# The attention stage's TensorE order and result banks, and TensorE's expert cycles written as a loop

## The chip, the cores and the metric

The kernel runs on one core of one Trainium2 chip. The metric is device time in microseconds (us), as a median over executions. Before the change it is 2863.99 us over three runs (2862.59 to 2865.1).

## The reference, cut to what matters

A batch of 64 images and texts is embedded, fused and put through one attention block and one block of 16 experts. The part that the change touches is the attention block (linear and causal: running sums over the 274 rows of each element) and the expert block that follows it:

```python
h = concat(image_tokens(x), text_encoder(x_txt))          # 64 x 274 x 192
# attention: q, k, v, gate from the layer-normed rows
q, k = elu(ln(h) @ Wq) + 1, elu(ln(h) @ Wk) + 1            # 4 heads of 64
S, z = running sums over rows of k v^T and of k
out  = (q S) / max(q . z, 1e-6)
h    = h + (out @ Wo) * sigmoid(ln(h) @ Wg)
# experts: top-1 of 16 for each row, at most 64 rows of an element to an expert
h    = h + (ln(h) + router_prob * expert(norm(ln(h))))     # 192 -> 768 -> 192
```

## The kernel before, in words

The program has three stages, one after the other: the text encoder with the image embedding, the attention stage (`fusion_phase`), and the expert stage (`moe_phase`). Each engine runs its own instruction stream; semaphores join them. Everything is fp32 but the small counting matmuls.

**The attention stage** takes 68 turns, written out without a loop. In turn `i` each engine works on several batch elements at once, at different steps: element `i` is normalised and transposed (flag `a`), element `i-1` gets its queries, keys, values and gate (`b1`), element `i-2` its attention and output projection (`b2`), element `i-3` its second normalisation and router logits (`c`), and element `i-4` its counts (`d`). An element's 274 rows are cut into three chunks of 99, 98 and 77.

TensorE's order in a turn before the change is: `queries_keys` (four products: queries from the first 128 channels over the full height of the array, queries from the last 64 channels in the two 64-row halves, keys from the last 64, keys from the first 128), `counts` (bf16), two transposes of the text rows, `attend` (64-row halves), `states`, `values_gate`, the transposes `turned(rt)` of the routed rows, `numerators`, the router logits, `turned(ln)` (the transposes of the next element's rows), the transposes of the attention's output `o`, `keys_turned`, and last the output projection (line 1087, called y here).

The eight accumulator banks are named B[0] to B[7]; B[3] to B[6] are the four that hold queries and keys, then scores, then values and gate, then numerators. Line 1087 writes its result into B[2] and B[1], the banks that also take the transposes of `o`. ScalarE (ACT) copies B[1] to `oT` (line 884), VectorE (DVE) copies B[2] to `oT` (line 1225), and the projection waits for both. On ACT the two copies of `xT` (lines 880 and 881) stand ahead of the copy of `oT`. DVE turns the projection into the new `h` (lines 1247 to 1252) and signals `h2_ready`; TensorE waits for that before the text transposes (line 1041), since these write B[1].

In `queries_keys` ACT reads the four banks one after the other, each with an Exp and a Relu (lines 847 and 848), as each product signals `qk_done`; the signal `qk_read` that follows lets `attend` write the bank again.

**The expert stage** works through 153 tiles of 128 rows. TensorE's cycle for tile `t` is `up(t+1)` (lines 1439, 1445), two transposes `turn_x(t+2)` (lines 1427, 1428), and `down(t)` (line 1459), whose weights are picked by an expert number that TensorE's sequencer loads (line 1450). Before, TensorE's 151 cycles are written out one by one, while VectorE, ScalarE and GpSimd run the same stage as loops. Weight tiles, row tiles and results are in rings.

Of the kernel before, what the change touches and what calls it, by code (L numbers as in the profile page):

```python
# [10 lines left out]
ALU = mybir.AluOpType  # L11
# [8 lines left out]
D = 192  # L20
# [586 lines left out]
def fusion_phase(nc, io, out, txt, txt_aff, ident, image_dram, rows_dram, table_dram, run, wo_low, expert_i, offs_i, sems):  # L607


    with ExitStack() as ctx:  # L610
# [220 lines left out]
        def _(act):  # L831
            act.wait_ge(made, MADE)

            def turn(i, p4, a, b1, b2, c, d):
# [32 lines left out]
                if c:  # L867
                    act.wait_ge(nT_turned, i - 2)
                    act.activation(nT[:, 0, 0:SEQ], B[1][:, 0:SEQ], ACT.Copy)
                    act.activation(nT[0:D1, 1, 0:SEQ], B[2][0:D1, 0:SEQ], ACT.Copy).then_inc(nT_ready, 1)  # L870
                if a:
# [5 lines left out]
                    mm.then_inc(ln1, 1)  # L877
                if a:
# [3 lines left out]
                if b2:  # L882
                    act.wait_ge(oT_turned, i - 1)
                    act.activation(oT[:, 0, 0:SEQ], B[1][:, 0:SEQ], ACT.Copy).then_inc(oT_ready, 1)  # L884
                if b1:
                    act.wait_ge(kt_turned, i)
                    act.activation(kt[:], B[0][0:CH, :].rearrange("p (c n) -> p c n", c=2), ACT.Copy).then_inc(kt_ready, 1)
# [6 lines left out]
        def _(pe):  # L894
# [50 lines left out]
            def queries_keys(m, p2, attended):  # L945

# [4 lines left out]

                def low(w, bank, c, start):
                    return pe.matmul(B[bank][:, 0:SEQ], w[:, 0, 128 * c:128 * c + 128], xT[:, p2, 0, 0:SEQ],
                                     start=start, stop=not start, skip_group_check=True)

                def high(w, bank, c, start):
                    rows = slice(D1 * c, D1 * c + D1)
                    return pe.matmul(B[bank][:, 0:SEQ], w[rows, 1, 128 * c:128 * c + 128], xT[rows, p2, 1, 0:SEQ],  # L958
                                     start=start, stop=not start, skip_group_check=True)

                for c in range(2):
                    low(wq, 3 + c, c, True)
                for c in range(2):
                    high(wq, 3 + c, c, False).then_inc(qk_done, 1)
                for c in range(2):
                    high(wk, 5 + c, c, True)
                for c in range(2):
                    low(wk, 5 + c, c, False).then_inc(qk_done, 1)
# [62 lines left out]
            def turn(i, p4, a, b1, b2, c, d):  # L1031
                p2 = p4 % 2
                q2 = 1 - p2
                if b1:
                    queries_keys(i - 1, q2, attended=b2)
                if d:
                    counts(i - 4)
                if a:
                    pe.wait_ge(tx_made, i + 1)
                    if c:  # L1040
# [588 lines left out]
```

## Time and profile before

| | |
|---|---|
| median of 3 runs | 2863.99 us |
| profiled execution | 2862.59 us, span of its instructions 2860.8 us (1.8 us around it) |
| granted TensorE clock over the span | 0.972 of full speed |
| busy: TensorE (matmul) | 2646.1 us, 92% of the span, 31036 records |
| busy: TensorE (weight load) | 2289.5 us, 80% |
| busy: VectorE, ScalarE, GpSimd | 59%, 37%, 50% |

An fp32 matmul shows as two records of the matmul engine, each with a weight load of its own. Matmul ends are modelled, and a matmul starts before the one ahead of it has ended, so the useful number is the distance from start to start. In the tables PE is TensorE's matmul side, PEld its weight loads, PEldq its sequencer.

### The profile page before, as it was taken

Reading aid. Unit: us, or ns where it says so; the run is one execution under the profiler, and the core shown is the slowest. Engines: PE = TensorE matmul, PEld = TensorE weight load, DVE = VectorE, ACT = ScalarE, POOL = GpSimd, SP = SyncE. Lnnn points to the kernel's source line nnn. Section 1 sums busy time; section 2 is a strip of 40 time slices with the busy share of each in tenths; the row PEclk is TensorE's granted clock in tenths of the full one; section 3 lists DMA queues with packets and bytes.
Section 4 is the critical chain, followed back from the end, with each engine's and each line's share of the span. In section 5 each row is a group of like instructions: output and inputs, shape, how many; then the busy total and the mean of one; then the engine's idle time right before and its main releaser. Section 6 shows DMA issues by size and latency. Waiting matters only on the chain. (4 is left out here: it accounts for less than half of the span.)

```text
span 2860.8 us, 83467 instructions
## 1 busy us (share of the span) xinstructions
PE 2646.1 (92%) x31036; PEld 2289.5 (80%) x31036; DVE 1682.1 (59%) x4767; ACT 1066.1 (37%) x2855; POOL 1417.4 (50%) x2080
## 2 busy tenths in 40 slices
PE   7998887888884999999999999999948999999998
PEld 7997776577743888888888888888837999999998
DVE  2105886688862777877777877777742333333332
ACT  1115554455533444445444445444401111111111
POOL 4402343043312666676666676666753444444443
PEclk9999999999987999999999999999959999999999
DMA  7980000000001111111111111111126556655563
GB/s 225 263 249 10 0 0 1 1 1 0 0 1 40 35 46 46 54 51 49 51 54 54 54 49 44 41 46 46 42 68 216 193 192 193 197 195 195 194 193 102
DMA packets 152255, 249.63 MB, mean 87 GB/s; under 512 B 47419, under 2 KB 111944, under 8 KB 152002
## 3 DMA queue, kind: packets, MB, share of 16 engines
q1 hardware_dynamic: 90290, 101.62, 12.5%
q10 hardware_dynamic: 35360, 99.89, 10.9%
q0 software_dynamic: 26352, 44.60, 4.5%
q8 instruction: 176, 2.88, 0.5%
q14 instruction: 77, 0.63, 0.2%
HBM read 185.06 MB, written 65.69 MB: 88 GB/s over the span
## 5 line engine op out<-in xcount | busy, mean ns | idle before, releaser
L1360 POOL DMA_INDIRECT out<-m_ob,m_ids x153 | 158.4, 1036 | 352.7 <-DVE m_ob L1497 347.6
L1393 ACT ACTIVATE m_hidT<-m_u 128x384 f32<-128x384 f32 x153 | 75.0, 490 | 484.2 <-PE m_u L1445 484.2
L1485 DVE TENSOR_SCALAR m_hidT<-m_u 128x384 f32<-128x384 f32 x153 | 85.3, 557 | 276.3 <-PE m_u L1445 276.3
L1439 PE MATMUL m_u<-m_xa,m_wi 128*128 128x128 f32 x1836 | 231.1, 276 | 0.9 <-ACT m_xa L1397 0.5
L1439 PEld LDWEIGHTS m_u<-m_xa,m_wi 128*128 128x128 f32 x1836 | 225.9, 193 | 1.5 <-issue 1.5
L813 POOL DMA_INDIRECT expert_table<-f_tid_i,f_slot x192 | 193.5, 1008 | 58.4 <-issue 53.2
L976 PE MATMUL f_quad<-f_wv,f_xT 128*99 128x256 f32 (+1 forms) x768 | 196.7, 391 | 0.0
L538 DVE TENSOR_REDUCE t_top<-t_scores 77x12 f32<-77x924 f32 x128 | 139.0, 1086 | 93.9 <-PE t_scores L420 93.9
L799 POOL TENSOR_TENSOR f_rs<-f_ve,f_minus_half 99x3 f32<-99x3 f32 x64 | 55.2, 863 | 278.0 <-DVE f_ve L1188 278.0
L1497 DVE SCALAR_TENSOR_TENSOR m_ob<-m_y,m_rows 128x192 f32<-128x192 f32 x153 | 63.9, 418 | 208.2 <-PE m_y L1459 208.2
L1459 PE MATMUL m_y<-g_wo_low,m_hidT 128*128 x918 | 176.0, 328 | 10.1 <-DMA m_wo_high<-in_wo 9.4
L822 POOL TENSOR_SCALAR f_ob<-f_rt 99x192 f32<-99x192 f32 x192 | 174.5, 919 | 17.9 <-DVE f_rt L1243 15.5
L1352 POOL DMA_INDIRECT m_rows<-token_rows,m_ids x153 | 155.0, 1013 | 54.1 <-issue 50.2
L1459 PE MATMUL m_y<-m_wo_high,m_hidT 128*128 x918 | 174.6, 327 | 0.0
L847 ACT ACTIVATE f_e<-f_quad 128x274 f32<-128x274 f32 x256 | 107.8, 421 | 162.2 <-PE f_quad L958 162.1
L547 DVE RECIPROCAL t_inv<-t_k_bank 128x77 f32<-128x77 f32 (+1 forms) x128 | 112.5, 879 | 87.1 <-PE t_k_bank L439 86.6
L1459 PEld LDWEIGHTS m_y<-g_wo_low,m_hidT 128*128 128x128 f32 x918 | 146.4, 191 | 10.8 <-issue 10.7
L1459 PEld LDWEIGHTS m_y<-m_wo_high,m_hidT 128*128 128x128 f32 x918 | 153.9, 191 | 0.0
L1087 PE MATMUL f_bank<-f_wo,f_oT 128*99 128x192 f32 x768 | 141.6, 335 | 11.9 <-ACT f_oT L884 11.0
L1014 PE MATMUL f_quad<-f_va,f_at 128*99 128x65 f32 x1536 | 150.0, 255 | 0.0
L976 PE MATMUL f_quad<-f_wg,f_xT 128*99 128x192 f32 (+1 forms) x768 | 146.6, 331 | 0.1
L540 DVE TENSOR_TENSOR t_lowered<-t_scores,t_top 77x924 f32<-77x924 f32 x128 | 142.9, 1117 | 4.4
(252 smaller groups left out, 6997.6 us busy)
## 6 DMA issues: line engine op xcount, KB each, us to landing
m_wi<-in_wi ACTq DMA_DIRECT2D x153, 576.0 KB
t_patches<-in_patches SPq DMA_DIRECT2D x49, 768.0 KB, 5.1
token_rows<-f_rt SPq DMA_DIRECT2D x64, 150.0 KB
token_rows<-f_rt SPq DMA_DIRECT2D x64, 148.5 KB
image_rows<-t_image ACTq DMA_DIRECT2D x49, 192.0 KB, 5.1
f_image<-image_rows SPq DMA_DIRECT2D x128, 73.5 KB
token_rows<-f_rt SPq DMA_DIRECT2D x64, 116.7 KB
out<-f_ob SPq DMA_DIRECT2D x64, 74.2 KB
```

The lines of the kernel that those rows point to most:

```text
L538: dve.tensor_reduce(out=top[:, par, :, :], in_=s, axis=AX.X, op=ALU.max).then_inc(topped, 1)
L540: dve.tensor_tensor(lowered[:, par, :, :, :], s, top[:, par, :, :].unsqueeze(3).to_broadcast(wide), ALU.subtract).then_inc(lower_done, 1)
L547: dve.reciprocal(inv[:, par:1 + 2 * par, :], d_ps[:, par:1 + 2 * par, :]).then_inc(inverted, 1)
L813: pool.indirect_dma_start(out=table_dram, out_offset=bass.IndirectOffsetOnAxis(ap=slot[rows, p2, n:n + 1], axis=0), in_=tid_i[rows, p2, n: ...
L822: mm = pool.tensor_scalar(ob[:, q, n, :], rt[:, q, n, 0:D], rt[:, q, n, 2 * D:2 * D + 1], None, ALU.mult)
L976: return pe.matmul(B[3 + bank][0:CH, col:col + width], xT[rows, p2, level, C_OFF[cc]:C_OFF[cc] + CH], w[rows, level, :], start=start, stop ...
L1014: mm = pe.matmul(to(n, g, r), at[:, 2 * g + r, C_OFF[n]:C_OFF[n] + CH], va[:, p2, n, 2 * g + r, :], start=False, stop=True, skip_group_che ...
L1087: mm = pe.matmul(bank[0:CH, col:col + D], oT[:, k, C_OFF[n]:C_OFF[n] + CH], wo[:, k, :], start=(k == 0), stop=(k == 1))
L1352: pool.indirect_dma_start(out=g[:, p, :], out_offset=None, in_=rows_dram, in_offset=bass.IndirectOffsetOnAxis(ap=idt[:, p:p + 1], axis=0), ...
L1360: pool.indirect_dma_start(out=out.rearrange("b t n -> (b t) n"), out_offset=bass.IndirectOffsetOnAxis(ap=idt[:, p:p + 1], axis=0), in_=ob[ ...
L1439: pe.matmul(ps_u[f // HC][:, c * TILE:(c + 1) * TILE], wi[:, w, f * 128:(f + 1) * 128], xa[:], start=(c == 0), stop=False, skip_group_chec ...
L1459: mm = pe.matmul(ps_y[:, 0:D], hidT[:, par, f, :], wo[:, ds(e, 1), f % HC, :].rearrange("p e n -> p (e n)"), start=(f == 0), stop=(f == FC ...
```

## The change

In the attention stage:

- `queries_keys` takes the key products in the order 128 channels, then 64 (before: 64, then 128), and waits for `h2_ready` ahead of the key product that goes to B[6]. The wait for `h2_ready` ahead of the text transposes goes.
- `keys_turned` moves from the end of the turn to the place ahead of `numerators`. ACT's copy of its result (line 887) moves up with it.
- The transposes of `o` come ahead of `turned(ln)`. ACT's and VectorE's copies of `oT` move ahead of those of `xT`.
- The projection writes B[0] and B[6], and waits for `kt_ready` (B[0]) and `xT_hi` (B[6]).

In the expert stage TensorE's 151 cycles become 18 written out, a loop of 7 turns with 18 cycles each, and 7 written out.

```diff
 # ScalarE, a turn
                     act.activation(nT[0:D1, 1, 0:SEQ], B[2][0:D1, 0:SEQ], ACT.Copy).then_inc(nT_ready, 1)
+                if b1:
+                    act.wait_ge(kt_turned, i)
+                    act.activation(kt[:], B[0][0:CH, :].rearrange("p (c n) -> p c n", c=2), ACT.Copy).then_inc(kt_ready, 1)
...
                     mm.then_inc(ln1, 1)
+                if b2:
+                    act.wait_ge(oT_turned, i - 1)
+                    act.activation(oT[:, 0, 0:SEQ], B[1][:, 0:SEQ], ACT.Copy).then_inc(oT_ready, 1)
                 if a:
                     act.wait_ge(xT_turned, i + 1)
...
-                if b2:
-                    act.wait_ge(oT_turned, i - 1)
-                    act.activation(oT[:, 0, 0:SEQ], B[1][:, 0:SEQ], ACT.Copy).then_inc(oT_ready, 1)
-                if b1:
-                    act.wait_ge(kt_turned, i)
-                    act.activation(kt[:], B[0][0:CH, :].rearrange("p (c n) -> p c n", c=2), ACT.Copy).then_inc(kt_ready, 1)
...
 # TensorE, queries_keys
-                for c in range(2):
-                    low(wq, 3 + c, c, True)
-                for c in range(2):
-                    high(wq, 3 + c, c, False).then_inc(qk_done, 1)
-                for c in range(2):
-                    high(wk, 5 + c, c, True)
-                for c in range(2):
-                    low(wk, 5 + c, c, False).then_inc(qk_done, 1)
+                for w, first in ((wq, 0), (wk, 2)):
+                    for c in range(2):
+                        if first + c == 3 and finished:
+                            pe.wait_ge(h2_ready, m - 1)
+                        pe.matmul(B[3 + first + c][:, 0:SEQ], w[:, 0, 128 * c:128 * c + 128], xT[:, p2, 0, 0:SEQ],
+                                  start=True, stop=False, skip_group_check=True)
+                    for c in range(2):
+                        rows = slice(D1 * c, D1 * c + D1)
+                        pe.matmul(B[3 + first + c][:, 0:SEQ], w[rows, 1, 128 * c:128 * c + 128], xT[rows, p2, 1, 0:SEQ],
+                                  start=False, stop=True, skip_group_check=True).then_inc(qk_done, 1)
...
 # TensorE, a turn
                 if a:
                     pe.wait_ge(tx_made, i + 1)
-                    if c:
-                        pe.wait_ge(h2_ready, i - 2)
...
+                if b1:
+                    keys_turned(i - 1, q2)
                 if b2:
                     numerators(i - 2, p2, projected=b1)
...
-                if a:
-                    pe.wait_ge(ln1, i + 1)
-                    if b1:
-                        pe.wait_ge(vg_ready, 4 * i)
-                    turned(ln, B[5], B[6]).then_inc(xT_turned, 1)
...
                     mm.then_inc(oT_turned, 1)
-                if b1:
-                    keys_turned(i - 1, q2)
+                if a:
+                    pe.wait_ge(ln1, i + 1)
+                    if b1:
+                        pe.wait_ge(vg_ready, 4 * i)
+                    turned(ln, B[5], B[6]).then_inc(xT_turned, 1)
                 if b2:
                     pe.wait_ge(oT_ready, i - 1)
                     pe.wait_ge(oT_high, i - 1)
                     for n in range(NC_):
-                        bank, col = (B[2], n * D) if n < 2 else (B[1], 0)
+                        bank, col = (B[0], n * D) if n < 2 else (B[6], 0)
+                        if n == 0 and b1:
+                            pe.wait_ge(kt_ready, i)
+                        if n == 2 and a:
+                            pe.wait_ge(xT_hi, i + 1)
...
 # VectorE, a turn: the copy of oT moves ahead of the copy of xT, and the gate reads B[0] and B[6]
...
 # TensorE, the expert stage
-            for t in range(TILES - 2):
-                cycle(t, t // 18, t % 18)
+            for k in range(18):
+                cycle(k, 0, k)
+            with pe.Fori(1, 8) as j:
+                for k in range(18):
+                    cycle(18 * j + k, j, k)
+            for t in range(144, TILES - 2):
+                cycle(t, 8, t - 144)
```

## Rows read from the trace of the kernel before

**Rows 1.** Two stages: length, busy PE, PEld, DVE, ACT, POOL (instructions), clock, DMA share, GB/s.

```profile
881.00:2046.00 1165.00, 1138.48 (x11335) 954.84 (x11335) 900.52 (x3226) 564.07 (x1622) 769.00 (x966) 0.99 0.17 47
...
2163.00:2861.00 698.00, 689.00 (x5760) 651.94 (x5759) 219.02 (x604) 115.37 (x301) 307.33 (x300) 0.99 0.57 183
```

**Rows 2.** Waits over the whole span: us in total, times, longest.

```profile
PEld f_bank L1087 <- ACT f_oT L884: 24.8, 64, 0.9
...
PEld f_quad L958 <- issue: 23.8, 64, 0.7
...
PE f_bank L1087 <- ACT f_oT L884: 11.0, 61, 0.4
```

**Rows 3.** Timeline of TensorE, one turn's start: start, us, instructions, idle before.

```profile
1518.77 2.19 PE L1087 MATMUL f_bank<-f_wo,f_oT 128*99 128x192 f32 x12 [0.17 <-ACT f_oT L884]
1520.79 1.09 PE L953 MATMUL f_quad<-f_xT,f_wq 128*128 128x274 f32 x4
1521.81 0.73 PE L958 MATMUL f_quad<-f_xT,f_wq 64*128 64x274 f32 x4
1522.37 0.63 PE L958 MATMUL f_quad<-f_xT,f_wk 64*128 64x274 f32 x4
1522.93 1.19 PE L953 MATMUL f_quad<-f_xT,f_wk 128*128 128x274 f32 x4
1523.96 0.17 PE L1024 MATMUL f_bank<-f_hot,f_tri 99*99 99x16 bf16 x1
...
1524.62 1.33 PE L916 MATMUL f_quad<-f_qk 64*99 64x99 f32 x24
```

**Rows 4.** One of the full-height query records: duration in ns, least, median, most.

```profile
L953 PE MATMUL f_quad<-f_xT,f_wq x4: 394/394/395, 1520.8 to 1521.5; 128*128 128x274 f32 x4
```

**Rows 5.** Weight load in the same turn, where the array's height changes.

```profile
1521.80 0.30 PEld L958 LDWEIGHTS f_quad<-f_xT,f_wq 64*128 64x128 f32 x4 [0.36 <-issue]
```

**Rows 6.** Timeline of ScalarE and VectorE in the same turn's start.

```profile
1521.84 0.78 DVE L1252 SCALAR_TENSOR_TENSOR f_h<-f_gated,f_h 99x576 f32<-99x576 f32 x1
...
1522.57 0.40 ACT L847 ACTIVATE f_e<-f_quad 128x274 f32<-128x274 f32 x1 [2.53 <-PE f_quad L958]
...
1523.70 0.43 ACT L847 ACTIVATE f_e<-f_quad 128x274 f32<-128x274 f32 x1
...
1524.55 0.46 ACT L848 ACTIVATE f_r<-f_quad 128x274 f32<-128x274 f32 x1
```

**Rows 7.** Timeline of the same turn's end, all engines.

```profile
1534.32 1.21 PE L1061 MATMUL f_bank<-f_wr,f_nT 128*99 128x64 f32 x12
...
1534.99 0.96 DVE L1218 TENSOR_TENSOR f_o<-f_quad,f_rden 99x768 f32<-99x768 f32 x1
...
1535.37 0.25 PE L902 MATMUL f_quad<-g_ident,f_ln 99*128 99x99 f32 x1
...
1535.79 0.23 PE L903 MATMUL f_quad<-g_ident,f_ln 77*64 77x77 f32 x1
...
1536.00 0.71 PE L1075 MATMUL f_bank<-g_ident,f_o 99*128 99x99 f32 x6
...
1536.55 0.62 PE L928 MATMUL f_bank<-g_ident,f_qk 128*99 128x128 f32 x4
...
1536.75 0.44 DVE L1225 COPY f_oT<-f_bank 128x274 f32<-128x274 f32 x1 [0.25 <-PE f_bank L1075]
1536.87 0.40 ACT L884 ACTIVATE f_oT<-f_bank 128x274 f32<-128x274 f32 x1
...
1537.34 1.85 PE L1087 MATMUL f_bank<-f_wo,f_oT 128*99 128x192 f32 x10 [0.17 <-ACT f_oT L884]
```

**Rows 8.** TensorE's sequencer in the expert stage: ns of one, least, median, most.

```profile
L1436 PEldq EVENT_SEMAPHORE  x152: 51/839/1132, 2149.7 to 2843.8; - x152
```

**Rows 9.** The branch of TensorE's loops in the text stage, the same way.

```profile
L181 PEldq COMPARE_BRANCH  x28: 76/208/236, 261.3 to 785.0; - x28
```

**Rows 10.** Instruction fetches over the span: packets, MB, share of 16 engines.

```profile
q8 instruction: 176, 2.88, 0.5%
```

More of the change, by code:

```diff
@@ L943, in states, with queries_keys @@
                 mm.then_inc(st_done, 1)
-            def queries_keys(m, p2, attended):
+            def queries_keys(m, p2, attended, finished):
                 pe.wait_ge(xT_lo, m + 1)
@@ L950, in queries_keys @@
                     pe.wait_ge(vg_ready, 4 * m)
[L952 to L959, printed above, removed]
-                for c in range(2):
-                    low(wq, 3 + c, c, True)
-                for c in range(2):
-                    high(wq, 3 + c, c, False).then_inc(qk_done, 1)
-                for c in range(2):
-                    high(wk, 5 + c, c, True)
-                for c in range(2):
-                    low(wk, 5 + c, c, False).then_inc(qk_done, 1)
+                for w, first in ((wq, 0), (wk, 2)):
[8 more added lines that the diff above has]
+                                  start=False, stop=True, skip_group_check=True).then_inc(qk_done, 1)
             def values_gate(m, p2, attended):
@@ L1034, in turn @@
                 if b1:
-                    queries_keys(i - 1, q2, attended=b2)
+                    queries_keys(i - 1, q2, attended=b2, finished=c)
                 if d:
@@ L1044, in turn @@
                 if b2:
+                    if c and not b1:
+                        pe.wait_ge(h2_ready, i - 2)
                     attend(i - 2, p2, projected=b1)
@@ L1219, in turn @@
                                       rden[:].unsqueeze(3).to_broadcast([CH, 2, 2 * NC_, AD]), ALU.mult).then_inc(o_ready, 1)
+                if b2:
+                    dve.wait_ge(oT_turned, i - 1)
+                    dve.tensor_copy(oT[:, 1, 0:SEQ], B[2][:, 0:SEQ]).then_inc(oT_high, 1)
                 if a:
@@ L1222, in turn @@
                     dve.tensor_copy(xT[:, p2, 0, 0:SEQ], B[5][:, 0:SEQ]).then_inc(xT_lo, 1)
-                if b2:
-                    dve.wait_ge(oT_turned, i - 1)
-                    dve.tensor_copy(oT[:, 1, 0:SEQ], B[2][:, 0:SEQ]).then_inc(oT_high, 1)
                 if c:
@@ L1247, in turn @@
                     dve.scalar_tensor_tensor(out=gated[:, 0:2, :], in0=th[:, p2, 0:2, :], scalar=1.0,
-                                             in1=B[2][0:CH, 0:2 * D].rearrange("p (c n) -> p c n", c=2), op0=ALU.add, op1=ALU.mult)
-                    ch.step(dve.scalar_tensor_tensor(out=gated[:, 2, :], in0=th[:, p2, 2, :], scalar=1.0, in1=B[1][0:CH, 0:D],
+                                             in1=B[0][0:CH, 0:2 * D].rearrange("p (c n) -> p c n", c=2), op0=ALU.add, op1=ALU.mult)
+                    ch.step(dve.scalar_tensor_tensor(out=gated[:, 2, :], in0=th[:, p2, 2, :], scalar=1.0, in1=B[6][0:CH, 0:D],
                                                      op0=ALU.add, op1=ALU.mult))
```

## Prediction

> **What bounds the kernel now.** I read the stages first, then who waits for whom, then one turn of the attention stage and one cycle of the expert stage in the timeline.
>
> The change touches two stages, and in both TensorE is the bound: 1138.48 of the attention stage's 1165.00 us and 689.00 of the expert stage's 698.00 us are matmul time, at a granted clock of 0.99, while VectorE has 900.52 us and 219.02 us of work there [rows 1]. So every stall or slower step that the change puts into TensorE's stream is paid in full, and what it takes off another engine pays nothing by itself.
>
> Who waits for whom shows what is left to win. The one wait of TensorE that comes back in each turn is that of the output projection for ScalarE's copy of `oT`: 11.0 us over 61 turns, and 24.8 us on the weight-load side, which starts to count earlier, since a weight load that can't be taken ahead is idle before the matmul is. Beside it stand 23.8 us that the weight loads of line 958 stood still for no semaphore, 64 times [rows 2]. The first is what moving the transposes of `o` aims at. The second is a price of the order of the products itself, and the change alters that order.
>
> A turn lasts 18.57 us: the projection starts at 1518.77 and again at 1537.34 [rows 3, 7].
>
> **The change, part by part.** All of this is for one turn; a full turn occurs some 62 times (61 waits are counted at line 1087 [rows 2]).
>
> *Order of the key products.* Four full-height records start at 1520.79, the next group at 1521.81, the next at 1522.37, the next at 1522.93, the counts at 1523.96: 1.02, 0.56, 0.56 and 1.03 us, 3.17 together [rows 3]. The pace inside a group comes from its length less one record: the first group is 1.09 long and one of its records 0.394 [rows 4], so the last of four starts 0.70 after the first, a pace of 0.23; four would be 0.92 without a change of height. Records of 64 rows run in pairs, one in each half: 0.46 for four at the same pace. So the full-height groups are 0.10 and 0.11 over their pace and the half-height groups 0.10 and 0.10. The array's height changes twice here, and each change costs 0.20: 0.10 on the way out, 0.10 on the way in. The weight load shows why: ahead of line 958 it stands idle for 0.36 us with no semaphore to wait for, then starts with its matmul [rows 5], where otherwise a load runs ahead under the matmul before it. In the old order the two half-height groups stand side by side and share one way in and one way out. In the new order (full, half, full, half, then the counts over 99 rows) there are four changes. Worked through: 1.02, then 0.46 + 0.20 = 0.66, then 0.92 + 0.20 = 1.12, then 0.66, together 3.46, and the first count without a load taken ahead some 0.07 more (a guess between nothing and the 0.10 of the other entries). 3.53 against 3.17: **+0.36**, bounds +0.29 and +0.40.
>
> The Trainium skill, page "TensorEngine Tiling (Array Packing)", section Key Properties, says that changing the tiling mode drains TensorE. It speaks against the change, and the trace agrees where the height changes: the idle 0.36 us of the weight load. The page gives the rule and the rows give the price; by an order that cost nothing to change, this term would be zero and the stage some 22 us shorter than I forecast.
>
> *ScalarE's reading of the four banks.* ScalarE starts 0.03 after the modelled end of the query group (1521.81 + 0.73 = 1522.54, Exp at 1522.57) and needs until 1523.70 for two banks; the last Relu ends at 1525.01 [rows 3, 6]. Before, the keys' first bank was complete two records ahead of the end, so ScalarE went on without a gap. After, both key banks are complete only with the last half-height pair. By the groups above the last half-height group starts at 1520.79 + 1.02 + 0.66 + 1.12 = 1523.59, its second pair 0.33 later at 1523.92 and ends 0.39 after that, at 1524.31. ScalarE's third bank so starts at about 1524.35 in place of 1523.70, and its fourth ends 1.31 later (as 1523.70 to 1525.01 before), at 1525.66; the signal reaches TensorE at about 1525.71. `attend` needs that bank with its 15th record of 24. It starts at 1524.98 in place of 1524.62, and by its length (1.33 with a tail of 0.25 for the last record) has a pace of 0.047, so the 15th is due 0.66 later, at 1525.64, and its weight load some 0.1 before: held by 0.07 to 0.17, **+0.10**, bounds nothing and 0.20. Behind it in TensorE's queue stand `states` and `values_gate`; VectorE's masks wait for `attend` and move with it.
>
> *The wait for `h2_ready`.* It moves from the text transposes (1524.4) to the second key product. The key products start at 1520.79 + 1.02 + 0.66 = 1522.47, and the second of them two records later, 0.33 + 0.23, at 1523.03, its load 0.23 ahead, at 1522.80; the last step of `h` on VectorE ends at 1521.84 + 0.78 = 1522.62 [rows 6]. With 0.05 for the signal there is 0.13 in hand, so nothing; with that cover gone it would cost what `h` is late, and the text transposes and `attend` behind it would be late by the same.
>
> *The end of the turn.* Before: the logits give way at 1535.37 to the six transposes of the next rows, at 0.08 each (1535.37 to 1535.79), done for the next by 1535.86. `o` is ready at 1534.99 + 0.96 = 1535.95, so its transposes start at 1536.00: 0.14 lost. They take 0.55. The four key transposes follow at 1536.55, at a pace of 0.11 (four and a tail of 0.27 make the 0.62), and would let the projection start at 1537.00. It starts at 1537.34, behind the copy of `oT` on ScalarE, 1536.87 + 0.40: 0.34 lost. Together 0.48 [rows 7].
>
> After: the key transposes are gone from here, and the transposes of `o` come straight behind the logits, at 1535.37 on the same scale. But `o` hangs on the numerators through three VectorE steps and isn't ready before 1535.95, since the numerators stand as far ahead of the logits as they did. TensorE so stands 0.63, until 1536.00. The moved transposes of `xT` don't cover this wait any more; they cover the next one. The copy of `oT` starts at 1536.75, released by the transposes (VectorE sat idle 0.25 for them), and ends at 1537.19. ScalarE, now free of the `xT` copies, ends at about 1537.15. With 0.05 for the signal the projection starts at 1537.24 to 1537.30, while TensorE is done with `o` and the six others at 1536.00 + 0.55 + 0.49 = 1537.04: 0.20 to 0.26 lost. Together 0.83 to 0.89 against 0.48: **+0.37**, bounds +0.30 and +0.50. The stall goes from the projection to the transposes of `o` and grows.
>
> *What costs nothing.* The four key transposes cost their 0.45 in the new place too. ScalarE's copy of them falls into the time in which it waits for the normalisation. The projection's last third waits for `xT_hi`: two ScalarE copies behind that of `oT`, 0.40 each as line 884, done about 0.9 after the projection starts, where it needs 1.3 for its first eight records (2.02 for twelve, 1518.77 to 1520.79) [rows 3]. The new banks hold nothing that is read at that time.
>
> The attention stage: 0.36 + 0.10 + 0.37 = 0.83 a turn, times 62: **+51 us**; with all low bounds 0.59 and 37 us, with all high ones 1.10 and 68 us.
>
> *TensorE's expert loop.* 126 of 151 cycles move into a loop of 7 turns. The work of the array is the same. The sequencer has to form thresholds and an address from a register. Once in a cycle it stands at line 1436, with a median of 0.839 us in a cycle of 4.5 us [rows 1, 8]; what is added before that point is covered. The address of the expert number lies behind it, on the way to the weight loads of `down`. The nearest row for the loop itself is the text stage's branch, 0.208 us [rows 9], which fits under the 0.839. Not shown is a loop of this length (18 cycles) on TensorE. Bounds: nothing, if all is covered; at the other end one register step of up to 0.15 us too many in 126 cycles, 19 us, plus 6 jumps back whose code has to come in again. A fetch of 16 KB costs 0.5% of 16 engines' 2860.8 us over 176 packets, 1.3 us [rows 10], so 8 us at one each. I take **+5 us**, near the low end, since the row of line 1436 is the nearest.
>
> The Trainium skill, page "Runtime: NRT & Kernel Launch", section Instruction fetch mechanics, says that a taken branch whose target isn't held stalls for a fetch. No row of this stage shows it before the change.
>
> The sum: the profiled execution took 2862.6 us (2860.8 and 1.8 around it); with 51 and 5 it takes 2918.6. The median of the runs is 1.4 us above this execution; I say **2920 us**.
>
> **The rivals.**
>
> 1. *The order costs nothing.* The half-height loads are held for another reason, and the new order pays no more than the old one. The 0.36 us without a semaphore speaks against it. Then 0.47 a turn stay, 29 us: 2898 with the loop.
> 2. *Faster: the waits at the turn's end go.* If `o` were ready when the logits end, both waits would shrink to the projection's 0.22, a gain of 0.26 a turn, and if the order of products cost nothing, the stage gained 16 us: 2848. It decides at the point where VectorE's three steps fit under the twelve logit records (1.05 us). By [rows 7] they end 0.58 past them, and the change moves nothing ahead there.
> 3. *The loop is the larger part.* The sequencer becomes late in each cycle, or the code comes in again with each jump: 27 us in place of 5, 2942. The fetch rule of the Trainium skill's page named above would be one half of this; the 8 us are worked out from a row. For it: the register steps of `down` lie behind the last wait. Against it: 0.839 us of slack [rows 8].
> 4. *No change.* The stalls replace each other and the loop is free: 2864. It needs both end-of-turn waits and the heights to come out even.
>
> **How the numbers follow.** The forecast (both terms in the attention stage, a cheap loop) 0.72, rival 1 0.08, rival 3 0.11, rival 2 0.05, rival 4 0.04. Faster by over 0.2% (5.7 us, about what a measurement of this kernel can tell from no change): 0.05; within it 0.04; slower 0.91. The range for 8 in 10 goes from 2894 (rival 1 with a free loop, or all low bounds less a little) to 2948 (all high bounds with half the loop's, or rival 3 with some more a turn).
>
> **What would show each step.** In the profile after: the turn 19.3 to 19.4 in place of 18.57; two idle weight loads of about 0.36 more in the key products; a wait of the transposes of `o` for VectorE in each turn, some 0.4 to 0.6 us by the page's count, and that of the projection still there but shorter; a ScalarE gap ahead of its third bank; the expert cycle still 4.53. The prediction is wrong if the weight loads are taken ahead across the change of height, if `o` is ready sooner, or if the expert cycle grows.

## The result, and the profile after

| | before | after |
|---|---|---|
| median of 4 runs each, us | 2863.29 (2862.21 to 2865.10) | 2916.77 (2915.04 to 2917.25) |
| ratio, 95% interval | | 1.0185 (1.0168 to 1.0203) |
| span of the profiled execution, us | 2860.8 | 2914.5 |
| turn of the attention stage, us (median of the distances between the starts of two projections) | 18.57 | 19.37 |
| expert cycle, us | 4.53 | 4.53 |

The change makes the kernel slower by 1.85%. Of the 53.7 us between the two spans, 49.0 lie between the first and the last projection (1174.1 us before, 1223.1 after), 3.7 ahead of the first (0.95 of them at the end of the text stage, which the change does not touch; the rest, in the start-up turns, I did not follow up) and 1.0 behind the last, in the expert stage.

The two stages of after, with the columns of [rows 1]: the attention stage is 52 us longer with the same work, and TensorE is busy for 96% of it (98% before); the expert stage keeps its 5760 matmuls and its length.

```profile
881.00:2098.00 1217.00, 1166.85 (x11350) 955.59 (x11351) 910.02 (x3228) 573.08 (x1623) 749.34 (x973) 0.99 0.16 45
2215.00:2914.00 699.00, 690.77 (x5760) 653.69 (x5760) 219.10 (x604) 115.65 (x301) 308.06 (x300) 0.99 0.56 182
```

TensorE's waits after, to be held against [rows 2]. Three lines wait for nothing the profile names, and together they stand for four idle weight loads a turn: line 958 128 times, line 954 64 times, and the counts 61 times. Before there were two a turn: line 958 64 times [rows 2], and line 953, on the way back to full height, 64 times, in this row of the kernel before:

```profile
PEld f_quad L953 <- issue: 23.4, 64, 0.6
```

In the waits after, the weight loads' wait for `oT` (now line 1082) is down from 24.8 to 17.6 us, and the matmuls have a new one of 30.6 us for `o`; their wait for `oT`, 11.0 us before, is 0.6 us.

```profile
PE f_bank L1063 <- DVE f_o L1213: 30.6, 63, 1.6
...
PEld f_quad L958 <- issue: 47.3, 128, 0.7
...
PEld f_quad L954 <- issue: 23.8, 64, 0.7
PEld f_bank L1015 <- issue: 22.1, 61, 0.4
...
PEld f_bank L1082 <- ACT f_oT L883: 17.6, 64, 0.9
```

A turn's start after (timeline; answers to [rows 3, 5, 6]). From the first product the groups start 1.02, 1.68, 2.80 and 3.46 us later. Each change of array height has its idle 0.36 us at the weight load. ScalarE finishes its second bank at 1573.25 and waits 0.51 us for the third.

```profile
1570.20 1.09 PE L954 MATMUL f_quad<-f_xT,f_wq 128*128 128x274 f32 x4
1571.22 0.73 PE L958 MATMUL f_quad<-f_xT,f_wq 64*128 64x274 f32 x4
1571.88 1.19 PE L954 MATMUL f_quad<-f_xT,f_wk 128*128 128x274 f32 x4
1573.00 0.73 PE L958 MATMUL f_quad<-f_xT,f_wk 64*128 64x274 f32 x4
1573.66 0.21 PE L1015 MATMUL f_bank<-f_hot,f_tri 99*99 99x16 bf16 x1
...
1574.37 1.47 PE L916 MATMUL f_quad<-f_qk 64*99 64x99 f32 x24
...
1571.88 0.76 PEld L954 LDWEIGHTS f_quad<-f_xT,f_wk 128*128 128x128 f32 x4 [0.36 <-issue]
1573.00 0.30 PEld L958 LDWEIGHTS f_quad<-f_xT,f_wk 64*128 64x128 f32 x4 [0.36 <-issue]
1573.66 0.12 PEld L1015 LDWEIGHTS f_bank<-f_hot,f_tri 99*99 99x99 bf16 x1 [0.36 <-issue]
...
1573.76 0.40 ACT L847 ACTIVATE f_e<-f_quad 128x274 f32<-128x274 f32 x1 [0.51 <-PE f_quad L958]
```

The same turn but one's end (timeline; answers to [rows 7]). The router's products give way at 1585.65; the transposes of `o` wait until 1586.28, those of `ln` follow, and the projection starts at 1587.57, 2.97 us after the router's first product (3.02 before).

```profile
1584.60 1.21 PE L1054 MATMUL f_bank<-f_wr,f_nT 128*99 128x64 f32 x12
...
1585.27 0.96 DVE L1213 TENSOR_TENSOR f_o<-f_quad,f_rden 99x768 f32<-99x768 f32 x1
...
1586.28 0.70 PE L1063 MATMUL f_bank<-g_ident,f_o 99*128 99x99 f32 x6 [0.47 <-DVE f_o L1213]
...
1587.02 0.44 DVE L1217 COPY f_oT<-f_bank 128x274 f32<-128x274 f32 x1 [0.80 <-PE f_bank L1063]
...
1587.57 0.86 PE L1082 MATMUL f_bank<-f_wo,f_oT 128*99 128x192 f32 x4
```

The branch of TensorE's new loop, and the instruction fetches over the span; columns as in [rows 9, 10]. The seven branches take as long as those of the text stage, and there are fewer fetches than before.

```profile
L1469 PEldq COMPARE_BRANCH  x7: 83/215/218, 2376.4 to 2865.4; - x7
```

```profile
q8 instruction: 139, 2.28, 0.4%
```

### The profile page after: what moved, and what is told of

Its sections match the earlier page's. It is cut to its first block and busy times, and to the rows that moved or that the text cites. A ratio compares the mean times of both kernels' runs of the same rounds, so it can differ in the third digit from the quotient of the medians.

```text
span 2914.5 us, 83626 instructions
## 1 busy us (share of the span) xinstructions
PE 2676.4 (92%) x31036; PEld 2291.7 (79%) x31037; DVE 1690.8 (58%) x4767; ACT 1075.5 (37%) x2855; POOL 1397.2 (48%) x2080
## 5 line engine op out<-in xcount | busy, mean ns | idle before, releaser
L822 POOL TENSOR_SCALAR f_ob<-f_rt 99x192 f32<-99x192 f32 x192 | 155.6, 820 | 90.5 <-DVE f_rt L1238 90.4
L1454 PEld LDWEIGHTS m_y<-g_wo_low,m_hidT 128*128 128x128 f32 x918 | 146.4, 191 | 10.7 <-issue 10.6
L1005 PEld LDWEIGHTS f_quad<-f_va,f_at 128*99 128x99 f32 x1536 | 141.1, 169 | 4.4
```

The lines of the kernel that those rows point to most:

```text
L822: mm = pool.tensor_scalar(ob[:, q, n, :], rt[:, q, n, 0:D], rt[:, q, n, 2 * D:2 * D + 1], None, ALU.mult)
L1005: mm = pe.matmul(to(n, g, r), at[:, 2 * g + r, C_OFF[n]:C_OFF[n] + CH], va[:, p2, n, 2 * g + r, :], start=False, stop=True, skip_group_che ...
L1454: mm = pe.matmul(ps_y[:, 0:D], hidT[:, par, f, :], wo[:, ds(e, 1), f % HC, :].rearrange("p e n -> p (e n)"), start=(f == 0), stop=(f == FC ...
```

## The experiments

All ratios are to the kernel before, measured on the same chip in the same rounds. The table has the median stretches of a turn on TensorE, from the first matmul of one group to the first of the next, in us; its last four columns are the first four runs below that change the attention stage.

| stretch | before | after | order alone | order undone | keys in wait | ln first |
|---|---|---|---|---|---|---|
| projection | 2.02 | 2.00 | 2.02 | 2.00 | 2.00 | 2.00 |
| query and key products | 3.17 | 3.46 | 3.46 | 3.17 | 3.46 | 3.46 |
| counts, text transposes | 0.66 | 0.70 | 0.70 | 0.66 | 0.70 | 0.70 |
| attend | 1.26 | 1.40 | 1.40 | 1.26 | 1.40 | 1.40 |
| states, values and gate, numerators | 7.75 | 7.75 | 7.75 | 7.75 | 7.75 | 7.75 |
| transposes of the routed rows, and of the keys where they stand there, up to the numerators | 0.69 | 1.08 | 0.69 | 1.08 | 0.69 | 1.08 |
| router's first product to the projection | 3.02 | 2.97 | 3.02 | 2.97 | 2.97 | 2.97 |
| turn | 18.57 | 19.37 | 19.04 | 18.90 | 18.98 | 19.37 |

**The loop undone.**

```diff
-            for k in range(18):
-                cycle(k, 0, k)
-            with pe.Fori(1, 8) as j:
...
+            for t in range(TILES - 2):
+                cycle(t, t // 18, t % 18)
```

> The changed kernel with TensorE's expert cycles written out again, 160 times, as they were; all else as changed. Theory (the loop costs nothing: its seven branches of 0.22 us end while the next weight load waits for work anyway, and no expert cycle after the change is longer than 4.53 us): the same as the changed kernel, 2914 to 2919 us. Rival (the loop costs what the prediction took, 5 us, or up to its bound of 27): 2912 down to 2890 us.

Measured: 2915.12 us (2913.16 to 2918.39), ratio 1.0185 (1.0171 to 1.0199): the changed kernel's own. (Written out are the 151 cycles of before.) The two intervals alone would leave room for a few us; the profiles are sharper: from the start of the last projection to the end it is 763.9 us with the loop, 764.1 without it, and 762.9 in the kernel before. The loop costs nothing that can be measured here; rival 3 of the prediction falls, and with it the 5 us that the sum had for the loop.

**The order alone.**

```diff
-                    queries_keys(i - 1, q2, attended=b2)
+                    queries_keys(i - 1, q2, attended=b2, finished=False)
```

with the changed `queries_keys` in place of the old one.

> The kernel before with only the new order of the query and key products (q low, q high, k low, k high); the old end of turn, old banks, old wait for the finished rows, old expert cycles. Theory: 0.33 us a turn for two more changes of array height in front of attend (products 3.17 to 3.46 us, the first step of the counts 0.03 to 0.07) and 0.14 us by which attend is held because ScalarE gets the key banks later, together 0.47 us in each of 62 turns: 2863 + 29 = 2892 us, and the turn 19.04 us. Rival 1 of the prediction (the order is free): 2863 us. Rival 2 (the hold of attend comes from the moved text transposes or from the end of the turn, not from the order): 2863 + 20 = 2884 us.

Measured: 2892.42 us (2890.79 to 2893.71), ratio 1.0103 (1.0088 to 1.0119), turn 19.04. The order costs 30.2 us, where 29 were expected, and every piece of it (products, counts, hold of `attend`) has the size that it has in the changed kernel. The waits of this kernel show the idle weight loads without any change at the turn's end:

```profile
PEld f_quad L958 <- issue: 47.0, 128, 0.7
...
PEld f_quad L954 <- issue: 23.8, 64, 0.7
PEld f_bank L1015 <- issue: 22.1, 61, 0.4
```

**The order undone.**

```diff
-                    queries_keys(i - 1, q2, attended=b2, finished=c)
+                    queries_keys(i - 1, q2, attended=b2)
...
-                        bank, col = (B[0], n * D) if n < 2 else (B[6], 0)
+                        bank, col = (B[0], n * D) if n < 2 else (B[2], 0)
```

> The changed kernel with the old order of the query and key products; to keep any wait out of the products, the third part of the output projection goes to bank 2 instead of bank 6 and the wait for the finished rows stands ahead of the text transposes again. What is left of the change is its end of turn and its loop. Theory (0.47 us a turn belong to the order, 0.33 to the end of the turn): 2917 - 29 = 2888 us, turn 18.90 us, and the wait ahead of the transposes of o still 0.63 us. Rival (the order is free, all is in the end of turn): 2917 us. If order and end overlap rather than add, this run and the one with the order alone together lose less, or more, than the 53 us of the whole change.

Measured: 2884.40 us (2882.27 to 2886.70), ratio 1.0077 (1.0063 to 1.0091), turn 18.90. What is left of the change costs 22.2 us; with the 30.2 of the order alone that makes 52.4 of the 53.5 us of the whole. The two parts add up, so each can be looked at alone.

**The key transposes in the wait.**

```diff
-                if b1:
-                    keys_turned(i - 1, q2)
                 if b2:
                     numerators(i - 2, p2, projected=b1)
...
+                if b1:
+                    keys_turned(i - 1, q2)
                 if b2:
...
                     pe.wait_ge(o_ready, i - 1)
```

> The changed kernel with the four key transposes (and ScalarE's copy of them) moved from in front of the numerators to between the router's products and the transposes of o, where TensorE idles 0.63 us in every turn. Theory (the end of the turn loses time because nothing covers VectorE's division): the transposes cost nothing there, 0.39 us leave the place in front of the numerators, the wait shrinks from 0.63 to about 0.2 us, and the turn falls by 0.39 us: 2917 - 24 = 2893 us. Rival 1 (what costs is not the wait but the work, the same 0.45 us wherever it stands): 2917 us. Rival 2 (ScalarE's copy of the keys, 0.60 us, now right ahead of its copy of oT, makes the projection late): the projection's wait grows from 0.2 to 0.5 us or more, 2900 to 2912 us.

Measured: 2888.01 us (2885.97 to 2890.41), ratio 1.0091 (1.0076 to 1.0107), turn 18.98: 27 us less than the changed kernel (2915.12 us without its loop in the same rounds). By the table the whole 0.39 us in front of the numerators goes, which is 24 us in 62 turns, and the end of the turn stays at 2.97. In the profiles 4.2 us more of the difference lie ahead of the first projection, in a stretch whose length also differs between other runs. The timeline shows why: the key transposes fit into the gap, and `o` is waited for all the same.

```profile
1527.48 1.21 PE L1052 MATMUL f_bank<-f_wr,f_nT 128*99 128x64 f32 x12
...
1528.53 0.63 PE L928 MATMUL f_bank<-g_ident,f_qk 128*99 128x128 f32 x4
1529.16 0.53 PEld L1063 LDWEIGHTS f_bank<-g_ident,f_o 99*128 99x128 f32 x6 [0.21 <-DVE f_o L1213]
...
1530.45 0.86 PE L1082 MATMUL f_bank<-f_wo,f_oT 128*99 128x192 f32 x4
```

**The transposes of ln first.**

```diff
+                if a:
+                    pe.wait_ge(ln1, i + 1)
...
                 if b2:
                     pe.wait_ge(o_ready, i - 1)
...
-                if a:
-                    pe.wait_ge(ln1, i + 1)
```

> The changed kernel with the transposes of ln ahead of those of o again; the key transposes stay in front of the numerators and the copies of oT stay ahead of those of xT. Theory of the chain (from the router's first product to the projection the path is VectorE's division, the transposes of o, the copies of oT: 1.68 + 0.54 + 0.74 us whatever TensorE does in its two gaps, and ln's 0.63 us only moves from the second gap into the first): no change, 2914 to 2919 us; the wait ahead of the transposes of o goes, and that ahead of the projection grows by about as much. Rival, by the prediction's sum (the wait of 0.63 us ahead of the transposes of o is itself what the new end of turn costs, so filling it must give 0.3 us or more a turn): 2898 us or less. Under the theory the end of turn is slower only because the key transposes left a gap in which they were free.

Measured: 2914.21 us (2913.79 to 2916.53), ratio 1.0180 (1.0166 to 1.0194), turn 19.37. Filling the wait of 0.63 us gives nothing: it comes back at the projection. The waits of this kernel say the same as sums; that for `o` is down from 37.5 us on the weight-load side to 10.8, and that for `oT`, which TensorE's matmuls hardly had in the changed kernel (0.6), is 36.7:

```profile
PE f_bank L1082 <- ACT f_oT L883: 36.7, 63, 0.6
...
PEld f_bank L1068 <- DVE f_o L1213: 10.8, 62, 0.6
```

So the path at the end of the turn is VectorE's division, the transposes of `o`, the copies of `oT`, and TensorE's other work there (the transposes of `ln` in this run, the key transposes in the run before) is free as long as it lies in one of the two gaps. The new end of turn loses because the key transposes were taken out of a gap and put where TensorE has none.

**Four full-height products, then four half-height ones.**

```diff
-                for w, first in ((wq, 0), (wk, 2)):
+                for n in range(4):
...
+                    pe.matmul(B[3 + n][:, 0:SEQ], w[:, 0, 128 * c:128 * c + 128], xT[:, p2, 0, 0:SEQ],
+                              start=True, stop=False, skip_group_check=True)
+                for n in range(4):
...
```

> The changed kernel with its query and key products in a third order: four full-height ones (banks 3 to 6), then four half-height ones. Two changes of array height, as before the change, but the first bank is finished about 0.9 us later. Theory (the price is per change of height, and attend is held by ScalarE, which needs 0.8 us for each of the four banks): products and counts back to 3.17 and 0.41 us, attend held about 1.2 us longer than now (1.4 to about 2.6 us), turn 19.37 - 0.33 + 1.2 = 20.2 us, 2917 + 54 = 2971 us. Rival 1 (the extra time of the products is due to the key banks' low halves coming first, not to the number of changes): products 3.46 us still. Rival 2 (attend's 0.14 us is not ScalarE's lateness): attend 1.26 to 1.40 us, 2896 us.

Measured: 2972.16 us (2970.52 to 2973.21), ratio 1.0380 (1.0366 to 1.0394), turn 20.34. The time is the expected one by luck, for another reason: the products took 3.73 us, because the wait for `h2_ready` in front of the fourth product was no longer covered. By the prediction's reckoning it had 0.13 us in hand. Without a wait that product would come 1.38 us behind the first (as in the next run) in place of 2.24; it comes at 1.96, and the wait shows in each turn:

```profile
PE f_quad L954 <- DVE f_h L1248: 24.7, 62, 0.4
```

The same order with the wait out of the way (third part of the projection in bank 2):

> The third order again (four full-height products, then four half-height ones), now with the third part of the output projection in bank 2 and the wait for the finished rows ahead of the text transposes. In the run before, that wait stood in front of the fourth product, earlier in the turn than in the changed kernel, and held it for about 0.56 us, so the products measured 3.73 us and told nothing of the changes of height. Theory (price per change of height; ScalarE's lateness holds attend): products 3.17 us, counts 0.41 us, text transposes and attend together about 2.36 us as in that run (1.65 in the changed kernel), turn 19.37 - 0.33 + 0.70 = 19.74 us, 2940 us. Rival (the products cost 3.46 us because the key banks' low halves come first, whatever the number of changes): turn 20.07 us, 2960 us.

Measured: 2930.88 us (2929.77 to 2936.00), ratio 1.0236 (1.0222 to 1.0250); the profiled execution, from which the stretches come, was the slowest of the five. 2940 us and a turn of 19.74 were expected, the rival had 2960. Products 3.06, counts 0.45, together 3.51 us, where the old order has 3.58 and the new one 3.91; text transposes and `attend` 2.36, turn 19.67. So the price goes with the number of changes of height, not with which half of a bank comes first. `attend` is held by ScalarE: the later the banks are complete, the longer.

```profile
PE f_quad L916 <- ACT f_r L848: 10.7, 63, 0.2
```

**Changes of height in the router's products.** The kernel before with:

```diff
-                            mm = pe.matmul(B[7][0:CH, n * RW:(n + 1) * RW], nT[:, k, C_OFF[n]:C_OFF[n] + CH], wr[:, k, :],
+                            rows = slice(0, (128, D1)[k])
+                            mm = pe.matmul(B[7][0:CH, n * RW:(n + 1) * RW], nT[rows, k, C_OFF[n]:C_OFF[n] + CH], wr[rows, k, :],
```

> The kernel before with the router's three products over the upper 64 values taken at half the array's height (the other half held zeros, so the result is the same): as many matmuls, 12, each with 64 columns, but six changes of array height where there was none. Theory (a pair of changes costs 0.33 us, as the key products show, 0.29 in the products and 0.04 behind them): the router's products grow from 1.05 to about 1.9 to 2.05 us and the turn by 0.9 to 1.0 us, 2863 + 56 to 62 = 2919 to 2925 us; nothing hides it, since the transposes of ln end just when o is ready. Rival (the price belongs to products of 274 columns, whose last columns must drain, and is small for 64): 2863 to 2880 us.

Measured: 2914.05 us (2912.82 to 2915.86), ratio 1.0178 (1.0164 to 1.0192), turn 19.41. Twelve records (six products of two records each), six of them with half of the array's rows in use, take 1.84 us in place of 1.05: 0.79 for three pairs of changes, 0.26 a pair, where the 274-column products have 0.33. The weight load stands idle for only 0.07 us at each of these six changes (1522.67 to 1522.74 at the first one), against 0.36 in the key products, so that idle time is a sign of a change but not its price. The turn grew by 0.84 us and the time by 51, less than the 0.9 to 1.0 and 56 to 62 that were expected. The rest of the turn is a balance: the waits behind it go (0.15), and 0.19 comes at the projection. The group's row of the timeline has the same twelve records as that of [rows 7], 0.70 longer:

```profile
1522.47 1.91 PE L1062 MATMUL f_bank<-f_wr,f_nT 128*99 128x64 f32 x12
```

**A shorter way to the projection**, in the kernel before; a part of its edit:

```diff
-                    mm.then_inc(oT_turned, 1)
+                        mm.then_inc((oT_low, oT_turned)[k], 1)
...
-                    pe.wait_ge(oT_high, i - 1)
-                    for n in range(NC_):
+                    for n, k in ((0, 0), (1, 0), (0, 1), (1, 1), (2, 0), (2, 1)):
+                        if (n, k) == (0, 1):
+                            pe.wait_ge(oT_high, i - 1)
```

> The kernel before with a shorter way to its projection: ScalarE copies the first half of oT as soon as three of the six transposes of o are done, between its two copies of xT, and the projection starts with two parts that need only this half (parts 1 and 2 go to bank 1, part 3 to bank 2). Order, banks, loop otherwise as before. Theory of the chain (before, the projection starts 0.79 us after the first key transpose, of which only about 0.47 are work): the 0.3 us of waiting go, turn 18.57 - 0.3 = 18.27 us, 2863 - 18 = 2845 us, faster than either kernel. Rival 1 (the second half, copied by VectorE until 0.48 us after the last transpose of o, holds the projection's third product): 2850 to 2858 us. Rival 2 (what is gained is waited for at the start of the next turn, where the products need xT, copied 0.4 us later): 2863 us.

Measured: 2862.00 us (2848.21 to 2863.96, 11 runs), ratio 0.9987 (0.9975 to 1.0000). My theory failed as to the time. The 0.33 us did go (0.46 from the first key transpose to the projection, 0.79 before), but the transposes of `ln`, which had come straight behind the router's products, now waited for ScalarE, and the turn stayed at 18.60. The timeline of the engines shows a loop without TensorE. GpSimd gives its rms scale at 1508.49; VectorE has waited 0.84 us for that, and has the next image's statistics at 1512.41; GpSimd's scale of `ln` follows until 1513.89, and ScalarE's `ln` behind it. From there GpSimd works with pauses of at most 0.3 us (base rows, three scatters, output rows, row statistics) until it gives the next rms scale, a turn later. The three legs, 4.0, 1.4 and 13.2 us, make up the turn of 18.60.

```profile
1503.48 1.40 POOL L825 TENSOR_TENSOR f_ob<-f_ob,f_rt 99x576 f32<-99x576 f32 x1
1504.98 1.38 POOL L785 TENSOR_TENSOR f_rs<-f_ve,f_minus_half 99x3 f32<-99x3 f32 x1
...
1507.59 0.90 POOL L794 TENSOR_TENSOR f_rms<-f_ms,f_minus_half 99x3 f32<-99x3 f32 x1
1512.49 0.86 POOL L799 TENSOR_TENSOR f_rs<-f_ve,f_minus_half 99x3 f32<-99x3 f32 x1 [4.00 <-DVE f_ve L1189]
...
1513.69 0.20 POOL L803 TENSOR_TENSOR f_nb<-f_none,f_ms 99x3 f32<-99x3 f32 x1
...
1508.59 1.08 DVE L1165 SCALAR_TENSOR_TENSOR f_rt<-f_ln,f_rms,f_lnw 99x192 f32<-99x192 f32 x3 [0.84 <-DVE f_ln L1156]
...
1515.40 0.30 PE L903 MATMUL f_quad<-g_ident,f_ln 99*128 99x99 f32 x1 [0.29 <-ACT f_ln L876]
```

Two of the eleven executions took 2848.2 and 2849.4 us, near what I had expected; no profile shows one of them, so what let them out of the loop stays open.

**GpSimd's scatters moved.** Each turn issues the scatters of the turn before, between the two chains of row statistics:

```diff
+                if i >= 5:
+                    scatter_ids(i - 1, 1 - p2)
                 if a:
                     pool.wait_ge(var1, i + 1)
...
-                if d:
-                    pool.wait_ge(slots_ready, i - 2)
...
```

> The kernel before with the shorter way to the projection, and with GpSimd's three scatters of token numbers moved: each turn issues those of the turn before, between its two chains of small row statistics, where GpSimd idles 4.0 us, instead of ahead of its output rows. Theory (with the shorter way the turn is set by a loop without TensorE: GpSimd 13.2 us from the ln scale over base rows, scatters and output rows to the next rms scale, then VectorE 3.8 us to the next image's statistics, then 1.4 us on GpSimd, together 18.6 us; 3.6 us taken out of it give TensorE the lead again): turn 18.57 - 0.33 = 18.24 us or a little more, 2842 to 2848 us. Rival 1 (another loop, over VectorE, stands right behind): turn 18.4 us or more, 2853 us or more. Rival 2 (the loop is not GpSimd's but that of the wait for ln's scale alone): 2862 us as without the move.

> The kernel before with only GpSimd's scatters moved. Theory (before, TensorE sets the turn of 18.57 us, with GpSimd's loop about as long right behind): the same, 2859 to 2864 us, at most the two odd turns of 19.3 and 20.1 us fall to the common length (up to 2 us). Rival (GpSimd's loop sets the turn before the change already): 2853 us or less.

Measured: with the shorter way 2856.29 us (2854.99 to 2857.47, 11 runs), ratio 0.9974 (0.9965 to 0.9983), turn 18.41; alone 2879.01 us (2876.63 to 2879.14), ratio 1.0052 (1.0038 to 1.0066), turn 18.71 in the median, with about half of the turns at 18.58 and most others at 18.9. Both theories missed: three scatters fill the gap and hold the scale of `ln`. Alone, TensorE waits for `ln` 27 times, 16.2 us, against four times and 10.6 us before, and its wait for `oT` grows from 11.0 to 15.8 us; that is 10 of the 15 us lost, and the rest was not followed up. In the kernel with the shorter way VectorE's statistics are there at 1508.62, GpSimd takes them up at 1509.17:

```profile
1508.19 0.96 POOL L785 DMA_INDIRECT expert_table<-f_tid_i,f_slot  x1 [0.30 <-issue]
1509.17 0.93 POOL L811 TENSOR_TENSOR f_rs<-f_ve,f_minus_half 99x3 f32<-99x3 f32 x1
...
1508.46 0.16 DVE L1193 TENSOR_TENSOR f_ve<-f_mv,f_eps 99x3 f32<-99x3 f32 x1
```

**One scatter moved, two left.** The same, with `scatter_ids(i, p2, (0, 1))` at the old place and only the third in the gap of the next turn:

> The kernel before with the shorter way to its projection and only one of GpSimd's three scatters in each turn moved into the gap between its two chains of row statistics; the other two stay ahead of the output rows. With all three moved, the turn measured 18.41 us: they filled the gap and held the second chain by 0.55 us (it began at 1509.17 us, VectorE had its input ready at 1508.62), and the transposes of ln waited 0.34 us for it. Theory (each of the two places has room for what it now gets, 1.3 of 3.8 us and 2.5 of 3.5 us): nothing but TensorE sets the turn, 18.57 - 0.33 = 18.24 us, 2842 to 2848 us. Rival (the way over VectorE, GpSimd and ScalarE to ln is itself as long as the turn): 18.35 us or more, 2852 us or more.

Measured: 2840.91 us (2838.41 to 2843.26), ratio 0.9925 (0.9911 to 0.9938), turn 18.20. This version beats both kernels: 0.75% under the one before, 2.6% under the changed one. One scatter moved without the shorter way was not run, so it is not shown that the gain needs both. GpSimd now idles 2.55 us ahead of the scale of `ln`, and the projection starts 0.46 us behind the first key transpose, with no wait ahead of it:

```profile
1524.65 0.71 PE L1082 MATMUL f_bank<-g_ident,f_o 99*128 99x99 f32 x6
...
1525.15 0.40 ACT L889 ACTIVATE f_oT<-f_bank 128x274 f32<-128x274 f32 x1
1525.20 0.62 PE L935 MATMUL f_bank<-g_ident,f_qk 128*99 128x128 f32 x4
...
1525.66 0.84 PE L1094 MATMUL f_bank<-f_wo,f_oT 128*99 128x192 f32 x4
```

## Where the prediction was right, and where it was wrong

It said 2920 us, within 2894 to 2948; 2916.77 was measured. The turn was to grow by 0.83 us and grew by 0.80.

- *Order of the key products*, +0.36: measured 0.29 in the products and 0.04 in the counts, **+0.33**. The start of every group stood where the sum had put it (1.02, 1.68, 2.80, 3.46). That it is the order that costs is shown by making and by undoing it alone; that the number of changes sets the price is shown by the third order and by the router's products. This agrees with the drain at a change of tiling mode of which the Trainium skill's page "TensorEngine Tiling (Array Packing)", section Key Properties, speaks: the kernels with more changes (the changed one, the order alone, the router's halves) lose 0.26 to 0.33 us with each pair more, and the weight loads idle 0.36 us at each change in the products.
- *ScalarE's reading*, +0.10: **+0.14**, there with the order alone and gone with it. In the changed kernel the profile names almost no wait of `attend` for ScalarE (0.3 us in two turns); that it is the cause rests on the third order, where the hold is larger and the wait is named in 63 turns.
- *The wait for `h2_ready`*, 0: right; no full turn of the changed kernel has it. How little covered it was, the third order showed unasked: there the products took 3.73 us with it and 3.06 without. The held weight load starts 1.95 us behind the first product in that run, and at 2.01 in the changed kernel, so 0.06 was in hand against the 0.13 worked out; the row of `h` on which the 0.13 rests ends 0.06 later in the changed kernel.
- *The end of the turn*, +0.37 for the waits, and nothing for the moved key transposes. As numbers these hold: without the 0.45 of the key transposes the stretch from the router to the projection grew by 0.40, with the wait for `o` at 0.63 as worked out, and the transposes cost 0.39 in the new place. As a cause, the step named the wrong edit. It put the longer wait down to the transposes of `xT`, which "don't cover this wait any more". Putting them back changed nothing; putting the key transposes back into a gap gave back 0.39 us a turn: the 0.34 that the end had lost by the table, and the 0.05 by which the stretch to the projection is shorter than before (by the earlier copies of `oT`, it seems; no run has these alone). The prediction had the two facts that decide, a path over VectorE and ScalarE that is about as long as before, and key transposes that leave its cover. It booked the move of the key transposes under what costs nothing, 0.45 in either place, and the loss as a wait that had lost another cover.
- *The expert loop*, +5: **about 0**. The mis-sized term: written out again the cycles gave the same time, so the branches of 0.215 us must fall under other waits, and the fetches went from 176 to 139. The slack of 0.839 us at line 1436 on which I had leaned is not to be seen in the loop: the row of the same wait (line 1431) has a median of 0.051 us with the loop and of 0.838 with the cycles written out again. Either the sequencer waits elsewhere or its lead is used up; which of the two stays open, and the expert cycle is 4.53 us in both.
- *The sum*: 0.80 × 62 = 50 us in the attention stage against 51 (49.0 between the first and the last projection), then 3.7 ahead of the first projection, which I had not counted, and 1 behind the last, where I had put 5. That the total comes within 4 us is in part luck: the two misses cancel.

Of the rivals, the free order and the large loop are refuted by runs of their own. The faster one needed `o` to be ready as the router's products end; its transposes could start only 0.63 us later. Rival 4, no change, is refuted by the time itself.

## What to carry to other kernels

A wait on the bounding engine says where the path has a gap, not what it costs: before moving work to fill it, write down the path that ends it (here division, transposes, copies) and see which of the engine's other work already lies in its gaps for nothing. Here work taken out of a gap cost its full time (0.39 us), and work moved from one gap to another cost nothing and gained nothing. And when the bounding engine's path is made shorter, look for the loop over the other engines that is nearly as long: 0.33 us a turn gained nothing until GpSimd's order was mended, and moving three scatters in place of one gave up some 14 of the 21 us that were to be had.

## What the runs showed of the hardware that was not expected

- A pair of changes between full and half array height costs 0.33 us around f32 products of 274 columns and 0.26 us around ones of 64 columns: a fifth less for work a quarter as wide. In the router, where half-height and full-height products took turns, they made twelve records 0.79 us longer than twelve of full height.
- A loop of 7 turns with 18 expert cycles each on TensorE costs no measurable time (2916.77 us with it, 2915.12 written out), with branches of 0.08 to 0.22 us each.
- Three scatters on GpSimd between two chains of small row statistics occupied it for about 4.2 us (1504.93 to 1509.15 in the kernel with all three moved), where from the old place they took 3.6 (1515.46 to 1519.10 in the kernel with the shorter way alone): enough to leave VectorE's next result, ready at 1508.62, waiting for 0.55 us.
